# One PSUM bank for O and four for the scores, second-layer evictions on ScalarE, an interleaved stack, and a new order of work

## What was changed

O has one PSUM bank, so that the first "pv" of each half waits for the copy of the half before it; ST has four. In the second layer ScalarE instead of VectorE copies the projections of q and k ("qk"), the values ("v") and the sums over later keys ("later") out of PSUM; the turned maxima ("rows") go to ScalarE in both layers. The six terms of the stack lie interleaved: a term's 16 rows stand six partitions apart and no longer side by side. The reciprocal of the slot gates is a step of its own, and the constants made from the ternary weights come later in VectorE's order (due at 60 us, before at 25 us), behind x's statistics; the loads of weights are two steps of the plan; a first-layer bias no longer waits for those constants. The plan has other costs, due times and order constraints; in it the "max" steps are due 1.4 instead of 1.0 group lengths ahead of their group.

```diff
-W_BANKS, ST_BANKS, PT_SLOTS = 3, 3, 2
+W_BANKS, ST_BANKS, PT_SLOTS = 3, 4, 2
+STACK_NS = 15000
...
-EMPTIES = {"wz": "act", "xT": "act", "gT": "act", "aT": "act"}
+EMPTIES = {"wz": "act", "xT": "act", "gT": "act", "aT": "act", "rows": "act", "later": "act"}
+EMPTIES_SECOND = {"qk": "act", "v": "act"}
...
 def emptier(step):
+    if step[0] in EMPTIES_SECOND and STAGES[step[1]][1] == 1:
+        return EMPTIES_SECOND[step[0]]
     return EMPTIES.get(step[0], "dve")
...
-    phase, lead = 170e3, 70e3
-    tg = phase / NG
+    lead = 95e3
+    phases = [215e3 if l == 0 else 175e3 for _, l in STAGES[1:] + STAGES[-1:]]
...
+    job("sp", ("weights", 0), 4500, 1.0, [("sp", ("load", 0))], 7000.0)
+    job("sp", ("weights", 1), 8000, 2.0, [("sp", ("weights", 0))], 9000.0)
...
-    job("dve", ("init", 0), 5000, 25e3, [("act", ("wz",))])
+    job("dve", ("gate",), 600, 25e3, [("act", ("wz",))])
+    job("dve", ("init", 0), 2400, 60e3, [("sp", ("weights", 1))])
...
-            job("sp", ("stack", k, ot), 28000, at(0.2) if ot == 0 else at(0.7),
+            job("sp", ("stack", k, ot), STACK_NS, at(0.2) if ot == 0 else at(0.7),
...
-                due = gs - tg + 0.8 * tg * i / NMX
-                job("pe", ("max", k, g, i), mm(n * wd, 1) + 60 * n * diag, due, [("sp", ("stack", k, g // 2))], PE_LAG)
+                due = gs - 1.4 * tg + 0.8 * tg * i / NMX if k or g else 20e3 + i
+                job("pe", ("max", k, g, i), mm(n * wd, 1) + 60 * n * diag, due, [("sp", ("stack", k, g // 2))]
+                    + ([("pe", ("max",) + turn + (NMX - 1,))] if turn else []), PE_LAG)
...
-                if kb == 0 and m + half >= 2:
-                    o = m + half - 2
+                if kb == 0 and m + half >= 1:
+                    o = m + half - 1
                     free = [("act", ("ocopy", o // 2 // NG, o // 2 % NG, o % 2))]
...
-        O = ctx.enter_context(nc.psum_tensor("O", [P, 2 * BANK], F32))
+        O = ctx.enter_context(nc.psum_tensor("O", [P, BANK], F32))
...
-                        sp.dma_start(stack[term * DH:(term + 1) * DH, ot * HC * T:(ot + 1) * HC * T],
+
+                        sp.dma_start(stack[term:KR:len(Q_PARTS), ot * HC * T:(ot + 1) * HC * T],
                                      parts[:, which[term], kind, :]).then_inc(turn.sem, 16)
...
-                pool.wait_ge(folded, 1)
+                if STAGES[k][1] == 0:
+                    pool.wait_ge(w_in["rest"], W_IN["rest"])
+                else:
+                    pool.wait_ge(folded, 1)
...
+            def projected(k, c):
+                act.wait_ge(*full(("qk", k, c)))
+                if c >= 2:
+                    act.wait_ge(*part3.upto(k, c - 1))
+                else:
+                    act.wait_ge(*part3.upto(k - 1, NW - 1 + c))
+                act.activation(proj[:, c % 2, :], bank_of(("qk", k, c)), ACT.Copy).then_inc(bank_empty["act"], 1)
...
-                act.activation(OT[:, t, :], O[:, t * BANK:(t + 1) * BANK], ACT.Copy).then_inc(o_copied.sem, 1)
+                act.activation(OT[:, t, :], O[:, :], ACT.Copy).then_inc(o_copied.sem, 1)
...
-                    if k or g:
-                        pe.wait_ge(*o_copied.upto(k, 2 * g + half - 1))
+                    if k or g or half:
+                        pe.wait_ge(*o_copied.upto(k, 2 * g + half))
```

More of the change, by code:

```diff
@@ L97, in plan @@
     PE_LAG = 230.0
-    job("pe", ("wz",), 200, 0.0, [], PE_LAG)
+    job("sp", ("weights", 0), 4500, 1.0, [("sp", ("load", 0))], 7000.0)
+    job("sp", ("weights", 1), 8000, 2.0, [("sp", ("weights", 0))], 9000.0)
+    job("pe", ("wz",), 200, 0.0, [("sp", ("weights", 0))], PE_LAG)
     job("act", ("wz",), 300, 0.0, [("pe", ("wz",))])
-    job("dve", ("init", 0), 5000, 25e3, [("act", ("wz",))])
+    job("dve", ("gate",), 600, 25e3, [("act", ("wz",))])
+    job("dve", ("init", 0), 2400, 60e3, [("sp", ("weights", 1))])
     job("pool", ("wmax",), 1000, 0.0, [("dve", ("init", 0))])
-    job("dve", ("init", 1), 1500, 27e3, [("pool", ("wmax",))])
-    job("pe", ("fold",), 1000, 28e3, [("dve", ("init", 1))], PE_LAG)
-    job("dve", ("fold",), 2500, 29e3, [("pe", ("fold",))])
+    job("dve", ("init", 1), 1200, 62e3, [("pool", ("wmax",))])
+    job("pe", ("fold",), 1000, 63e3, [("dve", ("init", 1))], PE_LAG)
+    job("dve", ("fold",), 2000, 64e3, [("pe", ("fold",))])
     for k, (b, l) in enumerate(STAGES):
-        t0 = lead + k * phase
-        tp = t0 - phase if k else 0.0
-        pre = phase if k else lead
+        phase = phases[k]
+        tg = phase / NG
+        t0 = lead + sum(phases[:k])
+        pre = phases[k - 1] if k else lead
+        tp = t0 - pre
         att = lambda f: t0 + f * phase
@@ L114, in plan @@
         if l == 0:
-            job("sp", ("load", k), 2000, at(0), [("sp", ("store", old, h)) for h in range(2)] if old >= 0 else [], 6000.0)
+            job("sp", ("load", k), 600, at(0) + 3.0 * k, [("sp", ("store", old, h)) for h in range(2)] if old >= 0 else
+                [("sp", ("weights", 1))] * k, 6500.0)
         for i in range(4):
@@ L118, in plan @@
             job("dve", ("stats", k, i), 850, at(0.01 * i), src)
-        job("dve", ("aggr", k), 1600 + 500 * l, at(0.04), [("dve", ("stats", k, i)) for i in range(4)]
+        job("dve", ("aggr", k), 1500 + 600 * l, at(0.04), [("dve", ("stats", k, i)) for i in range(4)]
             + ([("dve", ("norm", k - 1, 3))] if k else []))
@@ L133, in plan @@
             job("act", ("xT", k, i), ac(512), at(0.05 + 0.01 * i), [("pe", ("xT", k, i))])
-        job("pool", ("bias", k), 4600, at(0.1), [("dve", ("norm", k, i)) for i in range(4)] + [("dve", ("fold",))])
+        job("pool", ("bias", k), 4600, at(0.1), [("dve", ("norm", k, i)) for i in range(4)]
+            + ([("dve", ("fold",))] if l else [("sp", ("weights", 1))]))
         for c in range(NW):
@@ L138, in plan @@
             land = [("sp", ("stack", k, 0))] if ot else ([("sp", ("stack", k - 1, 1))] if k else [])
-            job("pe", ("qk", k, c), mm(1024, 4), due, [("act", ("xT", k, 2 * hf + 1))], PE_LAG)
-            job("dve", ("qk", k, c), dv(512) * (4 if l == 0 else 1), due,
+            job("pe", ("qk", k, c), mm(1024, 4) + 60, due, [("act", ("xT", k, 2 * hf + 1)), ("sp", ("weights", 0))], PE_LAG)
+            job(emptier(("qk", k)), ("qk", k, c), 3100 if l == 0 else ac(512), due,
                 [("pe", ("qk", k, c))] + ([("pool", ("third", k, c - 2))] if c > 1 else [("pool", ("third", k - 1, NW - 2 + c))] if k else []))
-            job("act", ("first", k, c), 640, due, [("dve", ("qk", k, c))] + land)
+            job("act", ("first", k, c), 640, due, [(emptier(("qk", k)), ("qk", k, c))] + land)
             job("pool", ("rest", k, c), 1180, due, [("act", ("first", k, c))])
@@ L147, in plan @@
             gone = [("pe", ("st", k - 1, 2 * ot + 1, NEX - 1))] if k else []
-            job("sp", ("stack", k, ot), 28000, at(0.2) if ot == 0 else at(0.7),
+            job("sp", ("stack", k, ot), STACK_NS, at(0.2) if ot == 0 else at(0.7),
                 [("pool", ("third", k, 4 * ot + 3))] + gone, 3000.0)
-        xt = [("act", ("xT", k, i)) for i in range(4)]
+        xt = [("act", ("xT", k, i)) for i in range(4)] + [("sp", ("weights", 1))]
         if l == 0:
@@ L156, in plan @@
             held = [("dve", ("hU", j, NT - 1)) for j in range(k) if STAGES[j][1] == 0][-1:]
-            for j, cost in enumerate((4000, 4200, 3600)):
+            for j, cost in enumerate((3400, 2400, 3150)):
                 job("dve", ("moe", k, j), cost, at(0.24 + 0.03 * j), [done] + held)
@@ L160, in plan @@
             job("act", ("moe", k), 500, at(0.3), [done])
-            job("dve", ("moe", k, 3), 5500, at(0.33), [("act", ("moe", k))])
+            job("dve", ("moe", k, 3), 4500, at(0.33), [("act", ("moe", k)), ("dve", ("gate",))])
             for n in range(NT):
@@ L182, in plan @@
                 gated = [("dve", ("moe", j, 3)) for j in range(k) if STAGES[j][1] == 0]
-                job("pool", ("suffix", k, n), 770, att(0.0), [("dve", ("v", k, i)) for i in range(4)] + gated
+                job("pool", ("suffix", k, n), 770, att(0.0), [(emptier(("v", k)), ("v", k, i)) for i in range(4)] + gated
                     + ([("pool", ("suffix", k, n + 1))] if n < 5 else []))
@@ L187, in plan @@
                 job("pe", ("later", k, n), mm(544 if n < 7 else 272, 4), att(0.03 + 0.01 * (7 - n)),
-                    [("dve", ("v", k, i)) for i in range(4)] + ([("pool", ("suffix", k, n))] if n < 6 else []), PE_LAG)
-                job("dve", ("later", k, n), dv(272), att(0.03 + 0.01 * (7 - n)), [("pe", ("later", k, n))]
+                    [(emptier(("v", k)), ("v", k, i)) for i in range(4)] + ([("pool", ("suffix", k, n))] if n < 6 else []), PE_LAG)
+                job("act", ("later", k, n), ac(272), att(0.03 + 0.01 * (7 - n)), [("pe", ("later", k, n))]
                     + ([("pool", ("ev", past[-1], NG - 1))] if past else []))
@@ L192, in plan @@
             gs = t0 + g * tg
```

(90 more changed lines are left out.)

12 lines of the change are left out of this document (4 added, 8 removed).

## The program it belongs to

```python
x = L0_attn_x                                  # (4, 1024, 256) float32, 16 heads of 16
xn = layernorm(x)
x = x + attn0(xn) + moe(xn)
xn = layernorm(x)
x = x + attn1(xn) + ternary_ffn(xn)

# attn0: q, k, v with bias; RoPE on q and k; causal softmax(q k^T / 4) v; output projection with bias
# moe:   32 slots of rank 16, top 2 kept: g = softmax(sc) * top2 mask, renormalised;
#        out = sum_s g_s (h U_s) V_s, times 0.9 + 0.2 * (g . sigmoid(attr Wa))
# attn1: scores * tril (a masked score is 0, not -inf), softmax over all 1024 keys / 32, output projection
# ternary_ffn: a second layernorm with weight and bias, @ sign(W).T * max|W| * gamma + beta
```

## The kernel as it stood

| | |
|---|---|
| median of 3 runs | 1692.64 us |
| the profiled execution, its time | 1687.55 us |
| its span | 1685.8 us |
| mean granted TensorE clock | 0.963 |
| TensorE busy | 1541.5 us, 91% |
| VectorE busy | 1196.2 us, 71% |
| ScalarE busy | 801.4 us, 48% |
| GpSimd busy | 238.8 us, 14% |
| queue of SyncE and ScalarE DMAs | 63.77 MB, 29.7% of 16 engines |

### Profiler output for the unedited kernel

The page is one execution under the profiler, slowest core; times in us unless marked ns, Lnnn a source line. Parts: engine busy times, 40 slices in busy tenths (PEclk is TensorE's granted clock), DMA queues, the critical chain, the costliest instruction groups (busy, mean ns, idle before and its releaser), DMA issues.

```text
span 1685.8 us, 26950 instructions
## 1 busy us (share of the span) xinstructions
PE 1541.5 (91%) x10398; PEld 800.2 (47%) x10398; DVE 1196.2 (71%) x2674; ACT 801.4 (48%) x1548; POOL 238.8 (14%) x196
## 2 busy tenths in 40 slices
PE   2787898998999999997989989899999999999997
PEld 1444444563446544554435644445445464446443
DVE  7855876767776777777767677676677778776881
ACT  1112454445554655543445355244555645563665
POOL 5211201003021202013011011110110122021000
PEclk9787999999999999997999999999999999999999
DMA  5336015060154206160420621502406060607000
GB/s 170 35 41 76 2 20 57 2 69 8 19 60 50 28 2 76 25 103 2 46 31 2 66 62 21 56 1 27 50 2 77 10 68 2 76 2 101 2 1 27
DMA packets 44095, 66.28 MB, mean 39 GB/s; under 512 B 7328, under 2 KB 18880, under 8 KB 43968
## 3 DMA queue, kind: packets, MB, share of 16 engines
q1 hardware_dynamic: 40800, 63.77, 29.7%
q10 hardware_dynamic: 3168, 0.79, 0.3%
HBM read 9.23 MB, written 4.19 MB: 8 GB/s over the span
## 4 chain that ended last, share of the span: by engine, by line
PE 77%; DVE 13%; DMA 3%; ACT 3%; issue 2%; SPq 1%; POOL 0%; DVEq 0%; ACTq 0%; POOLq 0%
PE WB L994 23%; PE O L1139 16%; PE ST L1119 14%; PE WB L1094 14%; PE ST L1122 3%; DMA QS<-nmT 3%; PE WB L1097 3%; DVE mxa L925 3%; DVE rope_b L815 2%; ACT PT L683 2%; PE WB L1147 2%; DVE mxb L925 1%; DVE WB L818 1%; DVE proj L819 1%; PE WB L1019 1%
## 5 line engine op out<-in xcount | busy, mean ns | idle before, releaser
L683 ACT ACTIVATE PT<-ST 128x512 f32<-128x512 f32 (+1 forms) x1216 | 624.9, 578 | 531.9 <-PE ST L1122 378.7
L925 DVE TENSOR_REDUCE mxa<-WB 128x1 f32<-128x512 f32 (+3 forms) x864 | 535.5, 664 | 127.9 <-PE WB L1094 64.9
L1119 PE MATMUL ST<-QS,KS 99*128 99x512 bf16 (+3 forms) x1536 | 430.1, 335 | 39.3 <-DMA QS<-nmT 24.9
L1094 PE MATMUL WB<-KS,QS 96*128 96x512 bf16 (+3 forms) x1536 | 444.2, 334 | 22.3 <-DVE proj L819 11.3
L1139 PE MATMUL O<-PT,Vaug 128*17 128x512 f32 (+3 forms) x3072 | 323.9, 496 | 5.4 <-ACT PT L683 3.0
L1094 PEld LDWEIGHTS WB<-KS,QS 96*128 96x128 bf16 x1536 | 146.2, 99 | 263.4 <-DVE mxa L925 93.3
L1119 PEld LDWEIGHTS ST<-QS,KS 99*128 99x128 bf16 x1536 | 148.5, 99 | 230.2 <-ACT PT L683 102.2
L925 DVE TENSOR_REDUCE mxb<-WB 128x1 f32<-128x384 f32 (+3 forms) x352 | 210.4, 635 | 21.0 <-PE WB L1097 19.5
L1097 PE MATMUL WB<-negmask,identb 128*128 128x128 bf16 x1024 | 201.6, 223 | 0.0
L1122 PE MATMUL ST<-negmaskT,identb 128*128 128x128 bf16 x1024 | 199.4, 223 | 0.0
L580 POOL TENSOR_TENSOR proj<-proj,parts 128x512 f32<-128x512 f32 x64 | 74.1, 1161 | 558.9 <-ACT parts L643 558.5
(11 more groups left out here) (140 smaller groups left out, 1354.0 us busy)
## 6 DMA issues: line engine op xcount, KB each, us to landing
QS<-parts SPq DMA_DIRECT2D x96, 256.0 KB, 9.2
KS<-parts SPq DMA_DIRECT2D x96, 256.0 KB, 9.3
x<-in_x SPq DMA_DIRECT2D x4, 1024.0 KB, 5.7
out<-x SPq DMA_DIRECT2D x8, 512.0 KB, 9.0
QS<-nmT ACTq DMA_DIRECT2D x32, 24.0 KB
w_q<-in_w_q SPq DMA_DIRECT2D x2, 256.0 KB, 6.2
w_k<-in_w_k SPq DMA_DIRECT2D x2, 256.0 KB, 6.2
cos<-in_cos SPq DMA_DIRECT2D x1, 512.0 KB, 5.2
```

The lines of the kernel that those rows point to most:

```text
L683: act.activation(PT[:, q % PT_SLOTS, j:j + n, 0:wd], src, ACT.Exp, scale=float(SCALE[STAGES[k][1]])).then_inc(exp_done.sem, 1)
L925: dve.tensor_reduce(dst, bank, AX.X, ALU.max).then_inc(emptied, 1)
L1094: mm = pe.matmul(bank[:, q * wd:(q + 1) * wd], QS[0:KR, h + qb * P:h + (qb + 1) * P], KS[0:KR, h + seg * BANK:h + seg * BANK + wd], start= ...
L1119: mm = pe.matmul(ST[:, o + i * wd:o + (i + 1) * wd], KS[0:KM, h + kb * P:h + (kb + 1) * P], QS[0:KM, h + q0:h + q0 + wd], start=True, stop ...
```

## Forecast, written ahead of the run

TensorE was taken to set the pace, with gains to be won where it starves. Terms of -15 - 13 - 10 - 8 + 7 = -39 us led from 1692.6 to about 1654 us, range 1612 to 1692 us.

## On the chip

The edit saved 5.5% of the run time.

The kernel after takes 1601.03 us (median; 1598.47 to 1602.41) against 1693.05 us before: ratio 0.9451, 95% interval 0.9437 to 0.9466, so about 92 us faster. The profiled execution has a span of 1599.6 us and a mean granted TensorE clock of 0.969.

A forecast was written before the change was run, and what follows sets the result against it.

The forecast's parts named there:

- Row maxima: VectorE loses the second layer's copies and finds maxima further ahead, 10 us: Row maxima on VectorE, about 65 us of the chain: fewer copies and "max" work found further ahead gain 10 us.
- Sends beside a shorter stack, two pieces saved, 13 us: Sending the maxima, about 50 us of the chain: shorter stack transfers shorten sends beside them; two pieces saved, 13 us.
- One bank for O, 7 us lost, and a fourth bank of scores is slack that ScalarE has already at 48% busy: O's halves wait for ScalarE's copies, a fifth staying bare: 7 us lost; the fourth score bank only gives ScalarE slack.
- The first stage starts sooner, 15 us, as constants and loads leave the front: First 180 us, TensorE idle 58.9 us: constants and their loads out of the way gain a quarter, 15 us.
- Less starving lifts the clock, 8 us: Low TensorE clocks, 0.83 to 0.91 in the first 180 us: less starving should lift them, gaining 8 us.
- TensorE is busy 196 of 200 us in a full stretch, so nothing that shortens the other engines is worth much there: Stretch from 440 to 640 us: TensorE busy 196.17 of 200 us, so shortening VectorE or ScalarE there gains little.

## Afterwards

### Why the prediction was right in its direction and too small in its size

The forecast was 1654 us, a gain of 39 us, by four gains and one loss; 1601.03 us was measured, a gain of 92 us, below the forecast range of 1612 to 1692 us. The main cause of the gain is two things of about the same size: the maxima computed further ahead, and the stack's transfers shortened by the interleaving. Put back alone, the one line of the plan that sets how far ahead the maxima are due costs 45 us, and the side-by-side stack, with the plan told of it, 40 us; three banks for the scores and two for O cost 15 us. These sum to 100 us, a little over the whole. Each of these three runs had its order made anew, which moves other steps too, so single prices are not exact. Interleaving alone, in the old order, gained 33 us, and all of the change but the interleaving, in an order made for it, 53 us. The other costs, due times and order constraints of the plan were not put back one by one; the three prices leave little for them, unless gains and losses among them cancel.

- "Row maxima: VectorE loses the second layer's copies and finds maxima further ahead, 10 us" was the step that failed most. The two halves of it have nothing in common. The copies are worth nothing: back on VectorE the kernel took 1598.4 us, with VectorE at 1186.9 instead of 1147.5 us busy. The lead, that is how far ahead the maxima are due, is worth 45 us. The term was sized by the 65 us that the maxima's reductions hold of the chain of waits, but the lead works by another way: in the third stage a group's maxima were sent 2.8 to 4.6 us before its first score in the kernel before, about the 2.9 us that such a send takes when undisturbed, and 12.1 to 20.7 us before it in the kernel after. A send then has a margin, in which TensorE does other work. Without the lead, and with the fast stack, the sends held 42.9 us of the chain against 8.0 us, and TensorE was idle 128.8 us against 95.2 us. So by the chains the sends account for 35 us of the 45 us; where the rest comes from is open.
- "Sends beside a shorter stack, two pieces saved, 13 us": the mechanism was right and the term mis-sized. Interleaving alone took 33 us off the kernel before (1661.2 us), and the sends' part of the chain fell from 49.5 to 19.6 us, by 30 us. Two slow pieces were counted; four of 8.9 to 9.9 us stood on the chain, and none over 5.0 us was left. A half of the stack itself lands after 17.1 instead of 30.1 us, but no piece of the stack stood on the chain before, so this has no price of its own there.
- "One bank for O, 7 us lost, and a fourth bank of scores is slack that ScalarE has already at 48% busy": the sign was wrong. With three and two banks the kernel was 15 us slower. The share of busy time is an average; in that run TensorE's loads of weights for the scores stood 99.9 us behind the exponentials, 63.7 us with four banks, and its matmuls for the scores 10.6 us, with four banks 3.7 us. The waits of "pv" for the copy out of O do not show: with one bank for O the trace puts none of TensorE's idle time before "pv" down to that copy. As the banks went back together, what the single bank for O costs by itself is not known.
- "The first stage starts sooner, 15 us, as constants and loads leave the front": in the first 60 us TensorE is busy 23.27 us after and 23.65 us before, so nothing was won there. The first stage does end 26.7 us earlier, but 14.7 us of that come with interleaving alone. No run put the start back by itself, so what is left of it is open.
- "Less starving lifts the clock, 8 us": the mean granted clock rose only from 0.963 to 0.969; between 120 and 180 us it rose from 0.83 to 0.99, and between 60 and 120 us it fell from 0.89 to 0.81. Over the whole profiled execution the clock stood at its lower level (0.5, 1.2 GHz) for 124.2 us before and 99.0 us after, and TensorE was busy in 105.5 us and 76.0 us of these. In the kernel before, a "pv" matmul of 512 columns had a median of 1.05 us at the lower level and 0.60 us at the upper one, so the 29.5 us less are worth 29.5 x (1 - 0.60 / 1.05) = 13 us, an estimate from these numbers. The sign was right; that less starving is the reason was not tested.
- "TensorE is busy 196 of 200 us in a full stretch, so nothing that shortens the other engines is worth much there" held for evictions and misled about the order. In that stretch it is 196.60 us after, yet second-layer stages became shorter, and TensorE's busy time as a whole fell by 37.1 us for the same 10398 matmuls (interleaving alone had left it at 1541.5 us). The time that the profile calls busy can still shrink; about 13 us of it go with the clock, by the estimate above, and the rest is open. The prediction placed TensorE's starving in the first 180 us, but the fourth stage, where TensorE was idle 21.4 us before and 10.1 us after, became 26.4 us shorter, as much as the first.

That an order depends on the transfer times it was made for is shown by the order of the kernel after run over a side-by-side stack without telling the plan: 1688.5 us, almost the time before, and 1636.8 us once the plan was told. There the in-order ScalarE stood up to 14.7 us for a landing that the plan had put earlier, exponentials and TensorE behind it.

### What to carry to other kernels

When an in-order engine consumes what a small DMA delivers, look at the time between the issue of that DMA and its first use: if it is hardly longer than the transfer, another transfer beside it can put the wait on the critical path, and producing further ahead can be worth more than the waits on the chain tell (here 45 us, where the sends' part of the chain changed by 35 us). A static order and the transfer times it assumes are one thing: change both together, and price a layout only after planning for it. The busy share of an engine tells neither that a deeper ring in front of it is useless (ScalarE at 48%, four score banks and one for O, 15 us) nor that relieving it helps (VectorE at 74% instead of 72%, nothing lost).

### What the runs showed of the hardware

The same 256 KB in the same packets land in 9.2 us on 16 neighbouring partitions and in 5.0 us on 16 partitions that stand six apart; over twelve DMAs (12 x 262,144 bytes) this is 104.5 GB/s in 30.1 us against 184 GB/s in 17.1 us. Four such DMAs may be in flight at a time in both. The Trainium skill, "SBUF — State Buffer", section "Door 1: The DMA port swizzle", says that the bandwidth of a DMA goes by how many of 16 ports its partitions reach, and gives 104 GB/s, measured with 1 MiB, for partitions 0 to 15, which reach four; the trace agrees, with 104.5 GB/s over twelve transfers of 256 KB. By that page's formula rows six apart reach 13 or 14 ports; at its 27.2 GB/s a port, the limit that its table gives for long transfers, this would be an estimate of 354 GB/s or more. The trace shows 184 GB/s, so something else limits the interleaved stack, which no run here isolates.

A small transfer pays for its neighbours: the send of 24 KB lands in about 2.9 us alone, in some 5 to 6 us while an interleaved stack is under way, and mostly in 9 to 10 us while a side-by-side stack is. So does a store of 512 KB: in the kernel before, six of the eight stores went beside the stack's DMAs and landed in 8.0 to 10.1 us, and the two alone in 2.9 us. With interleaving alone the three beside the stack took 4.3 to 4.9 us. In the kernel after, the order keeps six of the eight apart from the stack, and all but one land in 2.9 us.
